# GpSimd multiplies the unit three back before it writes the next drive, not after it

## The chip, the cores and the metric

The kernel runs on one core of one Trainium2 chip. The metric is the device time of one execution in microseconds, lower is better.

## The reference, cut to what matters

A small language model tower over two sequences of 1,024 tokens: an embedding with a spectral part, a bidirectional Mamba block, a linear layer, a causal attention and a quantised MLP. The change lies in the Mamba block, whose core for each direction is this recurrence:

```python
dA = jnp.exp(dt[..., None] * A)
dBu = dt[..., None] * Bm[:, :, None, :] * u[..., None]

def step(h, ins):
    dA_t, dBu_t, C_t = ins
    h = dA_t * h + dBu_t
    y = jnp.einsum('bdn,bn->bd', h, C_t)
    return (h, y)
```

There are 512 inner channels, 16 states, and 1,024 time steps for each of the two sequences and two directions.

## The kernel before, in words

The recurrence is cut into 8 chunks (NCH) of 512 time steps. Chunks 0, 2, 4 and 6 open a pass (`opens_pass`); chunks 1, 3, 5 and 7 continue one. Each chunk is cut into 32 units, numbered i = 0 to 31: one state and one pair of 128-channel blocks. Units 0 to 15 are the first pair, 16 to 31 the second. A unit takes these steps, and every engine walks through the units in its own written order:

- SyncE loads the rows of B and C for the unit, broadcast to 128 partitions (`b_bc`, L446, and `c_bc`, L453). Each has four buffers. The load of C for unit n waits until unit n - 4 is weighed, and the load of B for unit n + 3 stands behind it in the queue. The load of B for unit n also waits for drive n - 4.
- GpSimd writes the drive, `dtu` times B, into one of seven `state` buffers (`drive`, L564). It waits until unit n - 7 is reduced.
- ScalarE writes the two decays (L1191) to PSUM (`decays`). Ahead of unit n's it waits until unit n - 2 is scanned or weighed. In a chunk that opens a pass it first copies the last column of unit n - 2 into `carry` (L1187).
- VectorE scans twice (L1523), one scan per channel block.
- The scanned state is weighed, that is multiplied with C. For 21 units of a chunk VectorE does it (L1530). For the other 11, units 0, 3, 6, 8, 11, 16, 19, 22, 24, 26 and 28, GpSimd does it in place (`weigh_here`, L583). `weigh_here` waits for both scans, and in a chunk that opens a pass also for ScalarE's carry copy of the unit, because it overwrites what the copy reads.
- TensorE reduces the weighed state (L770), a unit of GpSimd two units late.

In between each engine has side work for the next chunk (`side`). TensorE projects u (L701, i = 6 to 9 and 11 to 14), x, z (L709) and dt. ScalarE applies silu to u (L1134, i = 12 and 17) and to z (L1140), with table loads. GpSimd makes two `dtu` products (`make_dtu`, L555, behind drive 6 and in step 27), and in chunk 0 it normalises the last token group behind drive 7 (L529). VectorE gates the output at i = 1 and 17 (`take_y`, L1538). Below, D11 is the drive and W11 the weighing of unit 11 by GpSimd, and D0' is the first drive of the next chunk.

Of the kernel before, what the change touches and what calls it, by code (L numbers as in the profile page):

```python
# [70 lines left out]
DRIVE_LEAD = 3  # L71
# [5 lines left out]
def opens_pass(c):  # L77
    return c % CHUNKS_PER_SEQ == 0
# [6 lines left out]
def carries_before(c, i):  # L85
    return UNITS * (c // CHUNKS_PER_SEQ) + i


def unit(c, i):
    return UNITS * c + i  # L90


def on_pool(n):
    return n % NST in ON_POOL[n // NST % PAIRS]
# [21 lines left out]
def tower(nc, x, out):  # L116
    g = x.__getitem__
    ctx = ExitStack()
    with ctx:
# [234 lines left out]
        def chunk_start(c):  # L354
            b, _, h = CHUNKS[c]
            return b * SEQ + h * CHUNK

        def padded_start(c):
            b, _, h = CHUNKS[c]
            return b * PADDED + PAD + h * CHUNK  # L360
# [141 lines left out]
        def _(pool):  # L502
# [20 lines left out]
            def norm_last_group():  # L523

                i = GROUPS - 1
                pool.wait_ge(transposed, i - 1)
                pool.wait_ge(rstd_ready, i + 1)
                for p in range(GRP):
                    pool.tensor_scalar(norm2[:, i % 2, p, :], resid[:, GRP * i + p, :], meanvar[:, i, p, 0:1],  # L529
                                       rstd[:, i, 1, p:p + 1], ALU.subtract, ALU.mult).then_inc(pool_normed, 1)  # L530
# [19 lines left out]
            def make_dtu(c, pair):  # L550
                s = slot_of(c)
                pool.wait_ge(dt_ready, PAIRS * c + pair + 1)
                pool.wait_ge(u_ready, MI * c + 2 * pair + 2)
                need(pool, out_projected, 2 * (c - 1))
                pool.tensor_tensor(dtu_s[s][:, 2 * pair:2 * pair + 2, :], dt_s[s][:, 2 * pair:2 * pair + 2, :],  # L555
                                   u_s[s][:, 2 * pair:2 * pair + 2, :], ALU.mult).then_inc(dtu_ready, 1)

            def drive(c, i):
                n, pair = unit(c, i), i // NST
                r = n % B_RING  # L560
                pool.wait_ge(dtu_ready, PAIRS * c + pair + 1)
                pool.wait_ge(b_loaded[r], 16 * (n // B_RING + 1))
                wait_reduced(pool, n - RING)
                pool.tensor_tensor(state[:, n % RING, :, :], dtu_s[slot_of(c)][:, 2 * pair:2 * pair + 2, :],  # L564
                                   b_bc[:, r, :].unsqueeze(1).to_broadcast([P, 2, CHUNK]),
                                   ALU.mult).then_inc(drive_ready, 1)

            def first_drive():

                pool.wait_ge(b_loaded[0], 16)  # L570
                for m in range(2):
                    pool.wait_ge(dtu_half, m + 1)
                    ins = pool.tensor_tensor(state[:, 0, m, :], dtu_s[0][:, m, :], b_bc[:, 0, :], ALU.mult)
                    ins.then_inc(drive_ready if m else drive_half, 1)

            def weigh_here(n):
                r, h = n % C_RING, state[:, n % RING, :, :]
                c, i = divmod(n, UNITS)
                pool.wait_ge(scanned, 2 * (n + 1))
                if opens_pass(c):  # L580
                    pool.wait_ge(carried, carries_before(c, i) + 1)
                pool.wait_ge(c_loaded[r], 16 * (n // C_RING + 1))
                pool.tensor_tensor(h, h, c_bc[:, r, :].unsqueeze(1).to_broadcast([P, 2, CHUNK]),  # L583
                                   ALU.mult).then_inc(pool_weighed, 1)

            pool.wait_ge(fold_ready, 2)
            for c in range(NCH):
                for i in range(UNITS):
                    if unit(c, i) == 0:
                        first_drive()  # L590
                    else:
                        drive(c, i)
                    if i == 6:
                        make_dtu(c, 1)
                    if c == 0 and i == 7:
                        norm_last_group()
                    n = unit(c, i) - DRIVE_LEAD
                    if n >= 0 and on_pool(n):
                        weigh_here(n)
                    if c + 1 < NCH and i == UNITS - 5:  # L600
                        make_dtu(c + 1, 0)

# [1184 lines left out]
```

## Time and profile before

| | us |
|---|---|
| median of 3 runs | 1199.65 (1197.28 to 1202.25) |
| the profiled execution, its time | 1195.48 |
| its span, first to last instruction | 1193.7 |
| chunk loop, about | 53 to 954 |

Busy time over the span: TensorE 83%, VectorE 83%, GpSimd 75%, ScalarE 53%. The last 240 us are the linear, attention and MLP layers, in which GpSimd has little to do. In the chunk loop three engines are nearly full, so an engine's share says less than the place of its few idle times.

### The profile page before, as it was taken

Reading aid. Unit: us, or ns where it says so; the run is one execution under the profiler, and the core shown is the slowest. Engines: PE = TensorE matmul, PEld = TensorE weight load, DVE = VectorE, ACT = ScalarE, POOL = GpSimd, SP = SyncE. Lnnn points to the kernel's source line nnn. Section 1 sums busy time; section 2 is a strip of 40 time slices with the busy share of each in tenths; the row PEclk is TensorE's granted clock in tenths of the full one; section 3 lists DMA queues with packets and bytes.
Section 4 is the critical chain, followed back from the end, with each engine's and each line's share of the span. In section 5 each row is a group of like instructions: output and inputs, shape, how many; then the busy total and the mean of one; then the engine's idle time right before and its main releaser. Section 6 shows DMA issues by size and latency. Waiting matters only on the chain.

```text
span 1193.7 us, 13195 instructions
## 1 busy us (share of the span) xinstructions
PE 996.1 (83%) x4436; PEld 672.3 (56%) x4436; DVE 987.9 (83%) x1115; ACT 638.1 (53%) x1049; POOL 893.0 (75%) x419
## 2 busy tenths in 40 slices
PE   7679859986997799879968986997655688999998
PEld 5355547555655564665546554754554574656554
DVE  5888999899989989998999899989999985354131
ACT  3876764665467546655764566567634331323432
POOL 4599899889979998998899889969999743020000
PEclk8889868977996799789878987996786699999999
DMA  8235444445444454444454444434585200000011
GB/s 250 93 112 176 142 143 147 156 150 167 142 140 132 158 172 147 134 163 157 131 165 149 148 148 162 159 118 152 177 294 179 81 1 1 1 0 1 1 36 36
DMA packets 86031, 149.82 MB, mean 126 GB/s; under 512 B 12017, under 2 KB 17991, under 8 KB 85673
## 3 DMA queue, kind: packets, MB, share of 16 engines
q1 hardware_dynamic: 85132, 148.38, 37.8%
q8 instruction: 35, 0.57, 0.2%
q10 hardware_dynamic: 832, 0.60, 0.2%
q14 instruction: 32, 0.26, 0.1%
HBM read 146.33 MB, written 2.62 MB: 125 GB/s over the span
## 4 chain that ended last, share of the span: by engine, by line
PE 53%; DVE 20%; ACT 9%; issue 9%; POOL 4%; DMA 4%; SPq 1%; POOLq 0%; DVEq 0%; ACTq 0%
PE psum L701 16%; PE psum L770 11%; DVE psum L1523 10%; PE psum L1038 5%; PE psum L746 4%; DVE state L1530 4%; DMA b_bc<-bc_scratch 4%; DVE state L1523 3%; ACT psum L1191 3%; PE psum L965 3%; PE psum L941 2%; POOL state L564 2%; PE psum L1013 2%; PE psum L928 2%; PE psum L709 2%
## 5 line engine op out<-in xcount | busy, mean ns | idle before, releaser
L564 POOL TENSOR_TENSOR state<-dtu,b_bc 128x1024 f32<-128x1024 f32 x255 | 595.1, 2367 | 12.0 <-PE psum L770 11.7
L770 PE MATMUL psum<-ident,state 128*128 128x128 f32 x2048 | 326.4, 320 | 160.6 <-DVE state L1530 145.8
L770 PEld LDWEIGHTS psum<-ident,state 128*128 128x128 f32 x2048 | 287.5, 167 | 256.2 <-DVE state L1530 132.1
L1191 ACT ACTIVATE psum<-dt,a_neg 128x512 f32<-128x512 f32 x512 | 332.9, 683 | 175.9 <-DVE state L1530 133.4
L583 POOL TENSOR_TENSOR state<-state,c_bc 128x1024 f32<-128x1024 f32 x88 | 208.2, 2366 | 47.1 <-issue 19.8
L1523 DVE TENSOR_TENSOR_SCAN psum<-psum,carry,state 128x512 f32<-128x512 f32 x168 | 206.0, 1272 | 8.4 <-ACT psum L1191 8.4
L1523 DVE TENSOR_TENSOR_SCAN psum<-psum,state 128x512 f32<-128x512 f32 x168 | 195.8, 1211 | 18.5 <-ACT psum L1191 15.9
L1530 DVE TENSOR_TENSOR state<-psum,c_bc 128x1024 f32<-128x1024 f32 x168 | 205.6, 1224 | 5.3
L701 PE MATMUL psum<-normT,fold_w 128*128 128x512 f32 x448 | 201.4, 592 | 0.0
L701 PEld LDWEIGHTS psum<-normT,fold_w 128*128 128x128 f32 x448 | 80.5, 190 | 81.1 <-issue 81.1
L1523 DVE TENSOR_TENSOR_SCAN state<-psum,carry,state 128x512 f32<-128x512 f32 x88 | 107.8, 1267 | 4.3 <-ACT psum L1191 4.3
L1523 DVE TENSOR_TENSOR_SCAN state<-psum,state 128x512 f32<-128x512 f32 x88 | 102.5, 1206 | 0.9 <-POOL state L564 0.9
L709 PE MATMUL psum<-z_w,normT 128*128 128x512 f32 x128 | 72.1, 696 | 0.0
L746 PE MATMUL psum<-out_w,dtu 128*128 128x256 f32 x256 | 58.7, 382 | 5.5 <-ACT dtu L1172 5.5
L1187 ACT COPY carry<-psum 128x2 f32<-128x2 f32 x84 | 13.2, 158 | 88.5 <-DVE state L1530 88.3
L625 POOL TENSOR_TENSOR qT<-rope 128x512 f32<-128x512 f32 x4 | 5.1, 1268 | 70.6 <-DVE rope L1660 70.6
L1038 PE MATMUL psum<-xT,w 128*128 128x512 f32 x128 | 55.7, 593 | 0.8 <-ACT xT L1310 0.8
L746 PEld LDWEIGHTS psum<-out_w,dtu 128*128 128x128 f32 x256 | 47.4, 190 | 13.1 <-ACT dtu L1172 7.4
L1683 DVE TENSOR_TENSOR mlp_q<-psum,b_q 128x512 f16<-128x512 f32 x8 | 5.5, 692 | 52.8 <-PE psum L928 52.8
L730 PE MATMUL psum<-low,row_w 49*128 49x512 f32 x64 | 46.0, 855 | 2.4 <-DVE dt L1506 1.6
L1143 ACT ACT_TABLE_LOAD x32 | 41.1, 1283 | 0.6
L1038 PEld LDWEIGHTS psum<-xT,w 128*128 128x128 f32 x128 | 24.0, 190 | 29.8 <-issue 28.2
(137 smaller groups left out, 1084.0 us busy)
## 6 DMA issues: line engine op xcount, KB each, us to landing
b_bc<-bc_scratch SPq DMA_DIRECT2D x256, 256.0 KB, 3.6
c_bc<-bc_scratch SPq DMA_DIRECT2D x256, 256.0 KB, 3.6
w<-in_w SPq DMA_DIRECT2D x2, 1024.0 KB, 7.7
out<-resid SPq DMA_DIRECT2D x8, 256.0 KB, 2.2
conv_bc<-in_f_conv_w SPq DMA_DIRECT2D x1, 1024.0 KB, 9.3
conv_bc<-in_b_conv_w SPq DMA_DIRECT2D x1, 1024.0 KB, 9.0
proj_w<-in_proj_w SPq DMA_DIRECT2D x1, 654.5 KB, 5.7
ids<-in_ids SPq DMA_DIRECT2D x2, 256.0 KB, 5.9
```

The lines of the kernel that those rows point to most:

```text
L564: pool.tensor_tensor(state[:, n % RING, :, :], dtu_s[slot_of(c)][:, 2 * pair:2 * pair + 2, :], b_bc[:, r, :].unsqueeze(1).to_broadcast([P, ...
L583: pool.tensor_tensor(h, h, c_bc[:, r, :].unsqueeze(1).to_broadcast([P, 2, CHUNK]), ALU.mult).then_inc(pool_weighed, 1)
L701: mm = pe.matmul(dst, fold_w[:, d, k, tap, m * P:(m + 1) * P], normT[:, k, off:off + CHUNK], start=(tap == 0 and k == 0), stop=(tap == TAP ...
L709: mm = pe.matmul(dst, normT[:, k, off:off + P], z_w[:, d, k, :], start=(k == 0), stop=(k == KD - 1))
L730: mm = pe.matmul(dst, row_w[0:LOW + 1, d, m * P:(m + 1) * P], low[0:LOW + 1, :], start=True, stop=True)
L746: mm = pe.matmul(dst[:, t * DM:(t + 1) * DM], dtu_s[slot_of(c)][:, m, tb * P:(tb + 1) * P], out_w[:, d, m, :], start=(m == 0), stop=(m == ...
L770: mm = pe.matmul(y_block(t, m2), state[:, n % RING, m2, t * P:(t + 1) * P], ident[:, :], is_transpose=True, start=(opens and t % 2 == 0 an ...
L1038: mm = pe.matmul(bank[2 + n % 4], w1[:, k, m * P:(m + 1) * P], x_[:, k, :], start=(k == 0), stop=(k == KD - 1))
L1143: act.preload_act_table_set("natural_log_exp_and_others")
L1191: act.activation(banks[:, m2, :], dt_s[slot_of(c)][:, m, :], ACT.Exp, scale=a_neg[:, d, q, m:m + 1]).then_inc(decay_ready, 1)
L1523: dve.tensor_tensor_scan(to, a, h, start, ALU.mult, ALU.add).then_inc(scanned, 1)
L1530: dve.tensor_tensor(state[:, n % RING, :, :], slot_banks(n), c_bc[:, r, :].unsqueeze(1).to_broadcast([P, 2, CHUNK]), ALU.mult).then_inc(we ...
```

## The change

In each step GpSimd's call of `weigh_here` for the unit three back moves from behind the drive (and behind `make_dtu(c, 1)` and `norm_last_group` where these stand) to ahead of the drive. Nothing else is changed.

```diff
             for c in range(NCH):
                 for i in range(UNITS):
+
+                    n = unit(c, i) - DRIVE_LEAD
+                    if n >= 0 and on_pool(n):
+                        weigh_here(n)
                     if unit(c, i) == 0:
                         first_drive()
                     else:
                         drive(c, i)
...
                     if c == 0 and i == 7:
                         norm_last_group()
-                    n = unit(c, i) - DRIVE_LEAD
-                    if n >= 0 and on_pool(n):
-                        weigh_here(n)
                     if c + 1 < NCH and i == UNITS - 5:
                         make_dtu(c + 1, 0)
```

GpSimd's rows in chunk 0 from D4 on, before (the last row is W6). L564 are drives, L583 weighings, L555 is `dtu`, L529 the normalising:

```order
L564 TENSOR_TENSOR state<-dtu,b_bc 128x1024 x3
L555 TENSOR_TENSOR dtu<-dt,u 128x1024
L583 TENSOR_TENSOR state<-state,c_bc 128x1024
L564 TENSOR_TENSOR state<-dtu,b_bc 128x1024
L529 TENSOR_SCALAR norm<-resid,meanvar,rstd 128x256 x4
L564 TENSOR_TENSOR state<-dtu,b_bc 128x1024 x2
L583 TENSOR_TENSOR state<-state,c_bc 128x1024
```

The same place of the changed kernel, from D3 to W6:

```order
L564 TENSOR_TENSOR state<-dtu,b_bc 128x1024 x3
L583 TENSOR_TENSOR state<-state,c_bc 128x1024
L564 TENSOR_TENSOR state<-dtu,b_bc 128x1024
L555 TENSOR_TENSOR dtu<-dt,u 128x1024
L564 TENSOR_TENSOR state<-dtu,b_bc 128x1024
L529 TENSOR_SCALAR norm<-resid,meanvar,rstd 128x256 x4
L564 TENSOR_TENSOR state<-dtu,b_bc 128x1024
L583 TENSOR_TENSOR state<-state,c_bc 128x1024
```

W3 now stands ahead of D6 and of `dtu`, and W6 ahead of D9.

GpSimd's rows of the second half of chunk 0 (every chunk but the last has the same), before: W16, D20 to D22, W19, D23 to D25, W22, D26, D27, W24, `dtu`, D28, D29, W26.

```order
L583 TENSOR_TENSOR state<-state,c_bc 128x1024
L564 TENSOR_TENSOR state<-dtu,b_bc 128x1024 x3
L583 TENSOR_TENSOR state<-state,c_bc 128x1024
L564 TENSOR_TENSOR state<-dtu,b_bc 128x1024 x3
L583 TENSOR_TENSOR state<-state,c_bc 128x1024
L564 TENSOR_TENSOR state<-dtu,b_bc 128x1024 x2
L583 TENSOR_TENSOR state<-state,c_bc 128x1024
L555 TENSOR_TENSOR dtu<-dt,u 128x1024
L564 TENSOR_TENSOR state<-dtu,b_bc 128x1024 x2
L583 TENSOR_TENSOR state<-state,c_bc 128x1024
```

In the changed kernel: W16, D19 to D21, W19, D22 to D24, W22, D25, D26, W24, D27, `dtu`, D28, W26, and then D29 as the first of two drives.

```order
L583 TENSOR_TENSOR state<-state,c_bc 128x1024
L564 TENSOR_TENSOR state<-dtu,b_bc 128x1024 x3
L583 TENSOR_TENSOR state<-state,c_bc 128x1024
L564 TENSOR_TENSOR state<-dtu,b_bc 128x1024 x3
L583 TENSOR_TENSOR state<-state,c_bc 128x1024
L564 TENSOR_TENSOR state<-dtu,b_bc 128x1024 x2
L583 TENSOR_TENSOR state<-state,c_bc 128x1024
L564 TENSOR_TENSOR state<-dtu,b_bc 128x1024
L555 TENSOR_TENSOR dtu<-dt,u 128x1024
L564 TENSOR_TENSOR state<-dtu,b_bc 128x1024
L583 TENSOR_TENSOR state<-state,c_bc 128x1024
L564 TENSOR_TENSOR state<-dtu,b_bc 128x1024 x2
```

From W16 to D29 there were 15 instructions ahead of D29, and there are 17 now, with D19 and W26 added. The orders of the other engines are the same.

## Rows read from the trace of the kernel before

**Rows 1.** The page, parts 1 and 4: busy time, and shares of the chain.
```profile
PE 996.1 (83%) x4436; PEld 672.3 (56%) x4436; DVE 987.9 (83%) x1115; ACT 638.1 (53%) x1049; POOL 893.0 (75%) x419
PE 53%; DVE 20%; ACT 9%; issue 9%; POOL 4%; DMA 4%; SPq 1%; POOLq 0%; DVEq 0%; ACTq 0%
```
**Rows 2.** Timeline of GpSimd, chunk 4: start us, us, what, [idle before <-releaser].
```profile
555.22 2.35 POOL L583 TENSOR_TENSOR state<-state,c_bc 128x1024 f32<-128x1024 f32 x1 [4.33 <-PE psum L770]
...
574.21 2.36 POOL L583 TENSOR_TENSOR state<-state,c_bc 128x1024 f32<-128x1024 f32 x1 [5.05 <-issue]
...
608.94 2.34 POOL L583 TENSOR_TENSOR state<-state,c_bc 128x1024 f32<-128x1024 f32 x1
...
618.19 6.98 POOL L564 TENSOR_TENSOR state<-dtu,b_bc 128x1024 f32<-128x1024 f32 x3
```
**Rows 3.** Timeline of ScalarE, the same chunk: carry copies of units 3, 11, 16.
```profile
524.75 0.20 ACT L1187 COPY carry<-state 128x2 f32<-128x2 f32 x1
...
554.89 0.19 ACT L1187 COPY carry<-state 128x2 f32<-128x2 f32 x1
...
573.88 0.20 ACT L1187 COPY carry<-state 128x2 f32<-128x2 f32 x1
```
**Rows 4.** Timeline of VectorE: chunk 3's unit 0; chunk 4; chunk 5's unit 0.
```profile
396.79 2.46 DVE L1523 TENSOR_TENSOR_SCAN state<-psum,carry,state 128x512 f32<-128x512 f32 x2 [1.11 <-ACT psum L1191]
...
539.36 2.32 DVE L1523 TENSOR_TENSOR_SCAN psum<-psum,state 128x512 f32<-128x512 f32 x2
...
555.91 2.35 DVE L1523 TENSOR_TENSOR_SCAN psum<-psum,state 128x512 f32<-128x512 f32 x2 [3.72 <-ACT psum L1191]
...
572.75 1.23 DVE L1538 TENSOR_TENSOR zT<-psum,zT 128x1024 f32<-128x1024 f32 x1 [1.73 <-PE psum L770]
...
610.40 2.32 DVE L1523 TENSOR_TENSOR_SCAN psum<-psum,state 128x512 f32<-128x512 f32 x2
...
622.07 2.46 DVE L1523 TENSOR_TENSOR_SCAN state<-psum,carry,state 128x512 f32<-128x512 f32 x2 [1.07 <-ACT psum L1191]
```
**Rows 5.** Timeline of TensorE, the same chunk, around the reduction of unit 26.
```profile
600.98 3.67 PE L770 MATMUL psum<-ident,state 128*128 128x128 f32 x16 [2.80 <-DVE state L1530]
...
611.34 1.97 PE L770 MATMUL psum<-ident,state 128*128 128x128 f32 x8 [2.65 <-POOL state L583]
...
618.87 1.91 PE L770 MATMUL psum<-ident,state 128*128 128x128 f32 x16
```
**Rows 6.** Timelines of GpSimd and VectorE, chunk 5: W22; units 24, 29.
```profile
703.57 2.37 POOL L583 TENSOR_TENSOR state<-state,c_bc 128x1024 f32<-128x1024 f32 x1 [0.34 <-DVE state L1523]
708.47 2.45 DVE L1523 TENSOR_TENSOR_SCAN state<-psum,carry,state 128x512 f32<-128x512 f32 x2
723.93 2.44 DVE L1523 TENSOR_TENSOR_SCAN psum<-psum,carry,state 128x512 f32<-128x512 f32 x2
```
**Rows 7.** Timelines of GpSimd, TensorE and ScalarE, chunk 0, steps 4 to 8.
```profile
74.66 2.36 POOL L583 TENSOR_TENSOR state<-state,c_bc 128x1024 f32<-128x1024 f32 x1 [2.62 <-PE psum L770]
79.30 4.86 POOL L529 TENSOR_SCALAR norm<-resid,meanvar,rstd 128x256 f32<-128x256 f32 x4
84.21 0.44 PE L682 MATMUL psum<-ident,norm 128*128 128x128 f32 x2 [0.77 <-POOL norm L529]
86.57 5.75 PE L701 MATMUL psum<-normT,fold_w 128*128 128x512 f32 x13
84.69 1.45 ACT L1117 ACTIVATE normT<-psum,affine 128x512 f32<-128x512 f32 x2 [0.74 <-PE psum L682]
```
**Rows 8.** Timelines of GpSimd and VectorE, chunk 7: W22; unit 29.
```profile
924.54 2.36 POOL L583 TENSOR_TENSOR state<-state,c_bc 128x1024 f32<-128x1024 f32 x1 [0.33 <-DVE state L1523]
942.93 2.44 DVE L1523 TENSOR_TENSOR_SCAN psum<-psum,carry,state 128x512 f32<-128x512 f32 x2
```
**Rows 9.** Line L583 in the whole trace: duration ns min/median/max; page part 6, a load.
```profile
L583 POOL TENSOR_TENSOR state<-state,c_bc x88: 2337/2362/2422, 60.5 to 945.4; 128x1024 f32<-128x1024 f32 x88
b_bc<-bc_scratch SPq DMA_DIRECT2D x256, 256.0 KB, 3.6
```

## The prediction

> **What bounds the kernel now.** I read the page first, then the timelines of the engines over one chunk of each kind. The page says only that TensorE, VectorE and GpSimd are all nearly full, and that the chain that ended last runs 53% through TensorE, 20% through VectorE and 4% through GpSimd [rows 1]. The timelines say where. Chunks 4 and 5 repeat as 2 and 3, and as 6 and largely 7. In each chunk there are two stretches.
>
> From about step 3 to step 17 TensorE runs without a pause, because the u projections stand in it. ScalarE waits for them before silu, VectorE waits for ScalarE at unit 13 (555.91) for 3.72 us, and for the reduction at the gate of step 17 for 1.73 us [rows 4]. A delay of VectorE or GpSimd in units 4 to 12 is swallowed by that 3.72 us.
>
> From step 17 to step 1 of the next chunk VectorE is the bound. It scans and weighs back to back, and TensorE waits for it [rows 5]. A stall of VectorE there moves the rest of the kernel.
>
> GpSimd is idle in chunk 4 at two places only: 4.33 us before W11 and 5.05 us before W16 [rows 2]. The releaser named there is not the true one. W11 starts at 555.22 and W16 at 574.21, each just behind ScalarE's copy `carry<-state`, which ends at 555.08 and 574.08 [rows 3]. Chunk 4 opens a pass, so `weigh_here` waits for this copy, and the copy stands behind silu, which waits for TensorE. From W16 on GpSimd never pauses until the next chunk: 19 instructions begin from 574.21 to 618.19 [rows 2], 43.98 / 19 = 2.315 us each.
>
> **The change part by part.** No instruction is added or removed. W(p) and D(p+3) change places for all 88 weighings. Where GpSimd doesn't wait, W comes one instruction (2.3 us) earlier, and the drive one instruction later. Where W had to wait, W cannot come earlier. The drive that used to fill the time before the wait now stands behind it, and everything behind it is late by one more instruction.
>
> *Second half of an opening chunk.* D19 used to be done before the wait for W16. W16 still begins at 574.21. Before, D29 was finished 15 instructions later, 574.21 + 15 x 2.315 = 608.94, which is when W26 began [rows 2]. Unit 29 was scanned at 610.40 [rows 4], so the slack was 1.46 us. Now D19 and W26 both stand ahead of D29: 574.21 + 17 x 2.315 = 613.57, and VectorE is late by 613.57 - 610.40 = 3.17 us in all. D27, and D19 by a little, stall it earlier, but those are within this sum, since all hang on the same GpSimd sequence. D30 and D31 come no later than the delayed scans want them. W26 is preceded by 15 instructions both before and after, so it begins at 608.94 as before, and the z projection behind its reduction [rows 5] is no earlier. What is given back is VectorE's idle time of 1.07 us before the next unit 0, at 622.07 [rows 4], which lay in ScalarE's shadow. So 3.17 - 1.07 = **2.1 us** for each of chunks 0, 2, 4 and 6, **8.4 us**. If ScalarE is late as well, the bound is 3.17 each, 12.7. If nothing is given up, it is 0.
>
> *First half of an opening chunk.* W3 must now wait for a carry copy that D6 and `dtu` covered, and D14 stands behind W11. The copy of unit 3 ends at 524.95 [rows 3]. W3, D6, `dtu`, D7, D8, W6 and D9 follow: 525.05 + 7 x 2.315 = 541.25, for the scan of unit 9 at 539.36 [rows 4], so VectorE falls 1.9 us behind there, the most in this half. D14 ends at 555.22 + 2 x 2.315 = 559.85, some tenths late at most. The 3.72 us at unit 13 and the 1.73 us at the gate of step 17 [rows 4] take both. Cost **0**. Were that cover gone, it would be some 2 us in each of three chunks.
>
> *Chunks that continue a pass.* W waits for the scans alone. Up to W22 the drives stay ahead of the scans when the swaps are followed through the timeline. W22 waits for its scan (703.57). W24 needs the scan of unit 24, 708.47 + 2.45 = 710.92, so it begins at 711.0 [rows 6]. Then W24, D27, `dtu`, D28, W26 and D29: 711.0 + 6 x 2.315 = 724.9, for a scan at 723.93 [rows 6]. **1.0 us** for each of chunks 1, 3 and 5, **3.0 us**. In chunk 7 nothing is prepared for a next chunk, so there is one instruction less: W22 at 924.54, then 8 instructions to the end of D29, 924.54 + 8 x 2.315 = 943.06, for a scan at 942.93 [rows 8]: **0.2 us** with the release.
>
> *Chunk 0, beginning.* W3 waited 2.62 us, until 74.66, for a carry copy, and then came D7 and the normalising at 79.30 [rows 7]. Now D6 and `dtu` stand behind W3. The normalising begins two instructions later, at 79.30 + 4.63 = 83.9, and ends at 88.8. TensorE transposes its last tile when it ends (84.21), ScalarE copies (84.69 to 86.14), and the first u projection begins at 86.57 [rows 7]. It will begin at 86.14 + 4.63 + 0.1 = 90.9. That is the head of TensorE's full stretch, so **4.3 us** arrive in full. If the scans already held it up by something else the lower bound is 0; the upper is two instructions, 4.63.
>
> *Loads.* C's buffer of a GpSimd unit is freed when W ends, never later than before. B's load for unit n waits for drive n - 4, which may be 2.3 us later. It lands in 3.6 us [rows 9], and the drive that reads it stands three instructions, 6.9 us, behind its release. Cost 0, and 3.3 us of cover remain.
>
> Sum: 8.4 + 3.0 + 0.2 + 4.3 = **15.9 us**. On the profiled execution that is 1195.48 + 15.9 = 1211.4, with a span of 1209.6. This execution lies 4.2 us under the median of the runs; from the median it is 1215.6. I take **1214**.
>
> GpSimd's durations might not stay as they are, for it now multiplies beside other VectorE instructions. The 88 weighings took 2337 to 2422 ns, median 2362, whatever VectorE did beside them [rows 9], so the sum leaves them as they are. If all took the longest, 60 ns more, the 17 instructions to D29 would add 1.0 us in four chunks and the 6 to 8 in the others 0.4 us, some 6 us in all. The Trainium skill (GPSIMD Engine Reference, 1. Specifications) says that GpSimd's SBUF interfaces are shared with VectorE, with contention from VectorE instructions in a 2-port mode or with two SBUF inputs. In this trace the spread of 85 ns is all that could be such contention.
>
> **The rivals.**
>
> *No measurable change.* GpSimd catches up, and only the head of chunk 0 costs: 1195.5 + 4.3 = 1199.8, or 1204 from the median. For it: the last chunk has almost nothing to lose, and TensorE's stretch swallows much. Against it: GpSimd has no idle time behind W16 in which to catch up [rows 2]. W16 would have to begin 3.17 us earlier, and it hangs on silu and TensorE.
>
> *Faster.* An earlier W26 lets TensorE reduce it earlier; it waited 2.65 us for exactly this [rows 5]. The z projection, silu and the decay of the next unit 0 follow, and VectorE's 1.07 us vanish four times: 1195.5 - 4.3 = 1191.2. It decides only if D29 has over 4.63 us of slack where the rows give 1.46, or if W16's wait is over an instruction earlier.
>
> *Slower than the sum.* GpSimd's instructions stretch as worked out above, +6, or TensorE's clock falls more often. Sixteen matmuls of L770 took 3.67 us behind an idle time of 2.80, and 1.91 in a busy stretch [rows 5]; one such place more on the chain in each of 7 chunks would be 7 x 1.76 = 12.3 us. From 1211.4: 1217 to 1224.
>
> That the change doesn't do what it says is excluded: GpSimd's order does change, the others' doesn't.
>
> **How the numbers follow.** My forecast, slower by 9 to 22 us, has 0.72. No measurable change has 0.13, faster 0.06, slower than the sum 0.09. The likeliest gives 1214. The range goes down to 1203 for the first rival, and for the case that opening chunks give back more than 1.07, and up to 1222 for a part of the last. A measurement of this kernel can tell about 0.5%, 6 us. Slower by over that is 0.72 + 0.09 and a little of the first rival's upper edge, 0.82; within it 0.13; faster 0.05.
>
> **What would show each step.** In the profile after: W16 of opening chunks still begins directly behind a carry copy, with some 7 us of idle time before it (5.05 + 2.3), and W11 with 6.6. VectorE waits for `POOL state L564` at units 19, 27 and 29 of opening chunks, together about 3.2 us, and at unit 29 of the others, about 1 us. Its 1.07 us wait for ScalarE is gone. From chunk 3's first scan to chunk 5's the distance was 622.07 - 396.79 = 225.3 us [rows 4] and will be 228.4. The first u projection begins near 90.9. The tail from the last scan on takes as long as before. It would be wrong if `weigh_here`'s wait for the carry copy moved, if ScalarE or TensorE fell behind in the second half too, so that the 1.07 us isn't given back, or if stalls in units 7 to 12 delayed the reductions that TensorE's full stretch needs.

## The result, and the profile after

The changed kernel takes 1214.36 us at the median (1213.74 to 1214.94, 4 runs), the kernel before 1198.47 (1194.99 to 1202.25, 4 runs). The ratio is 1.0139, 95% interval 1.0113 to 1.0165: slower by 1.4%, or 16 us. The prediction said 1214, slower. The profiled execution has a span of 1212.8 us against 1193.7, which is 19.1 more.

The page of the changed kernel, parts 1 and 5 (busy time; then a group of instructions with mean ns and the idle time before it, with its releaser). A line number is one higher below the inserted lines.

```profile
PE 1004.5 (83%) x4436; PEld 677.0 (56%) x4436; DVE 986.6 (81%) x1115; ACT 637.5 (53%) x1049; POOL 893.4 (74%) x419
...
L1524 DVE TENSOR_TENSOR_SCAN psum<-psum,state 128x512 f32<-128x512 f32 x168 | 196.2, 1214 | 33.6 <-POOL state L564 20.9
...
L1524 DVE TENSOR_TENSOR_SCAN state<-psum,state 128x512 f32<-128x512 f32 x88 | 102.5, 1206 | 5.1 <-POOL state L564 5.1
```

VectorE's and GpSimd's busy times are within 1.3 us of before [rows 1]. Their operations did not become slower; VectorE waits for GpSimd's drives. TensorE's busy time is 8.4 us higher, for a reason given below. The two groups show 26.0 us of it, where the same two had 3.6 before.

The timeline of GpSimd in chunk 4, of the changed kernel: W11, D14 to D18, W16, D19 to D21, and then W26, D29 and D30. It answers to [rows 2].

```profile
568.44 2.36 POOL L583 TENSOR_TENSOR state<-state,c_bc 128x1024 f32<-128x1024 f32 x1 [2.32 <-PE psum L771]
570.75 11.63 POOL L564 TENSOR_TENSOR state<-dtu,b_bc 128x1024 f32<-128x1024 f32 x5
587.42 2.36 POOL L583 TENSOR_TENSOR state<-state,c_bc 128x1024 f32<-128x1024 f32 x1 [5.04 <-issue]
589.75 6.99 POOL L564 TENSOR_TENSOR state<-dtu,b_bc 128x1024 f32<-128x1024 f32 x3
...
622.18 2.34 POOL L583 TENSOR_TENSOR state<-state,c_bc 128x1024 f32<-128x1024 f32 x1
624.48 4.67 POOL L564 TENSOR_TENSOR state<-dtu,b_bc 128x1024 f32<-128x1024 f32 x2
```

ScalarE's carry copies of units 11 and 16 in the same chunk, of the changed kernel. They end at 568.30 and 587.29, and W11 and W16 begin 0.14 and 0.13 us behind them, as before.

```profile
568.11 0.19 ACT L1188 COPY carry<-state 128x2 f32<-128x2 f32 x1
...
587.10 0.19 ACT L1188 COPY carry<-state 128x2 f32<-128x2 f32 x1
```

The timeline of VectorE in chunk 4 of the changed kernel: the gate of step 17, units 19, 27 and 29, and unit 0 of chunk 5. It answers to [rows 4].

```profile
585.97 1.23 DVE L1539 TENSOR_TENSOR zT<-psum,zT 128x1024 f32<-128x1024 f32 x1 [1.23 <-PE psum L771]
...
592.14 2.34 DVE L1524 TENSOR_TENSOR_SCAN state<-psum,state 128x512 f32<-128x512 f32 x2 [0.30 <-POOL state L564]
...
617.62 2.35 DVE L1524 TENSOR_TENSOR_SCAN psum<-psum,state 128x512 f32<-128x512 f32 x2 [0.76 <-POOL state L564]
...
626.87 2.35 DVE L1524 TENSOR_TENSOR_SCAN psum<-psum,state 128x512 f32<-128x512 f32 x2 [2.27 <-POOL state L564]
...
637.42 2.45 DVE L1524 TENSOR_TENSOR_SCAN state<-psum,carry,state 128x512 f32<-128x512 f32 x2
```

VectorE waits at units 19, 27 and 29 for 0.30 + 0.76 + 2.27 = 3.33 us, where 3.17 were forecast. The 1.07 us ahead of the next unit 0 are gone, because VectorE itself is late there.

To see where the 19.1 us arose I cut the loop at VectorE's 16 gates (`take_y`, at step 1 and step 17 of the chunks). "First half" is from the gate at step 1 to that at step 17, when TensorE is full; "second half" is from step 17 to the next step 1, when VectorE is the bound. The differences between the trace after and that of before, in us:

| stretch | difference |
|---|---|
| up to the gate of step 17 in chunk 0 (122.12 to 126.02) | +3.9 |
| second halves of chunks 0, 2, 4, 6 | +2.09, +2.41, +2.13, +2.13 |
| second halves of chunks 1, 3, 5 | +1.48, +0.84, +0.82 |
| chunk 7, first half and rest | +0.35, +0.63 |
| first halves of chunks 1 to 6 | +2.13, +2.03, +0.24, -1.90, -1.78, +0.07 |
| behind the loop | +1.5 |

The first four lines come to 3.9 + 8.8 + 3.1 + 1.0 = 16.8 us. They were forecast as 15.9. The last two lines, +0.8 and +1.5, were not.

Where the first halves differ by about 2 us, TensorE's granted clock does. These rows are six microseconds of chunk 1 behind the gate of step 1, at the same place of the program: before, and then after (columns: stretch, length, busy us and count of each engine, granted clock, DMA share, GB/s).

```profile
186.00:192.00 6.00, 5.33 (x31) 4.58 (x30) 5.93 (x6) 3.24 (x6) 6.00 (x4) 1.00 0.08 28
```

```profile
192.00:198.00 6.00, 5.32 (x17) 4.10 (x16) 5.70 (x5) 3.21 (x6) 6.00 (x4) 0.58 0.50 128
```

Before, TensorE was granted the full clock, 2.4 GHz, in this stretch. After, it was mostly at 1.2 GHz. The same 16 matmuls of `out_project`, before and then after:

```profile
187.08 3.72 PE L746 MATMUL psum<-out_w,dtu 128*128 128x256 f32 x16 [0.68 <-ACT dtu L1172]
```

```profile
193.37 5.54 PE L747 MATMUL psum<-out_w,dtu 128*128 128x256 f32 x16 [0.68 <-ACT dtu L1173]
```

That is 1.82 us more, and all of TensorE's full stretch stands behind them. In chunks 4 and 5 it went the other way, a few instructions earlier: `out_project` took 3.72 us in both kernels there, but the reduction just ahead of it was faster after the change. In chunk 4, before and then after:

```profile
519.92 3.67 PE L770 MATMUL psum<-ident,state 128*128 128x128 f32 x16 [1.14 <-DVE state L1530]
```

```profile
535.05 1.97 PE L771 MATMUL psum<-ident,state 128*128 128x128 f32 x16 [0.63 <-DVE state L1531]
```

Behind the loop, one stretch of 30 us was granted 0.94 on average instead of 1.00; before, and then after:

```profile
985.10:1015.10 30.00, 24.87 (x87) 14.80 (x87) 17.90 (x48) 5.72 (x12) 10.00 (x8) 1.00 0.00 1
```

```profile
1002.70:1032.70 30.00, 25.47 (x83) 14.90 (x82) 16.48 (x43) 5.24 (x10) 10.02 (x8) 0.94 0.00 0
```

The 1.5 us stand in the eight matmuls of its first q projection, before and then after:

```profile
988.74 3.67 PE L1013 MATMUL psum<-xT,wq 128*128 128x512 f32 x8 [2.58 <-issue]
```

```profile
1006.32 5.23 PE L1014 MATMUL psum<-xT,wq 128*128 128x512 f32 x8 [2.57 <-issue]
```

### The profile page after: what moved, and what is told of

Its sections match the earlier page's. It is cut to its first block and busy times, and to the rows that moved or that the text cites. A ratio compares the mean times of both kernels' runs of the same rounds, so it can differ in the third digit from the quotient of the medians.

```text
span 1212.8 us, 13195 instructions
## 1 busy us (share of the span) xinstructions
PE 1004.5 (83%) x4436; PEld 677.0 (56%) x4436; DVE 986.6 (81%) x1115; ACT 637.5 (53%) x1049; POOL 893.4 (74%) x419
## 3 DMA queue, kind: packets, MB, share of 16 engines
HBM read 146.33 MB, written 2.62 MB: 123 GB/s over the span
## 5 line engine op out<-in xcount | busy, mean ns | idle before, releaser
L564 POOL TENSOR_TENSOR state<-dtu,b_bc 128x1024 f32<-128x1024 f32 x255 | 595.5, 2362 | 6.4 <-PE psum L771 6.3
L771 PE MATMUL psum<-ident,state 128*128 128x128 f32 x2048 | 330.1, 323 | 168.2 <-DVE state L1531 161.6
L583 POOL TENSOR_TENSOR state<-state,c_bc 128x1024 f32<-128x1024 f32 x88 | 207.5, 2358 | 71.8 <-issue 27.8
L1524 DVE TENSOR_TENSOR_SCAN psum<-psum,state 128x512 f32<-128x512 f32 x168 | 196.2, 1214 | 33.6 <-POOL state L564 20.9
L710 PE MATMUL psum<-z_w,normT 128*128 128x512 f32 x128 | 69.4, 673 | 0.0
L747 PE MATMUL psum<-out_w,dtu 128*128 128x256 f32 x256 | 62.4, 400 | 5.5 <-ACT dtu L1173 5.5
L747 PEld LDWEIGHTS psum<-out_w,dtu 128*128 128x128 f32 x256 | 50.0, 201 | 14.8 <-ACT dtu L1173 8.0
L731 PE MATMUL psum<-low,row_w 49*128 49x512 f32 x64 | 44.5, 830 | 2.3 <-DVE dt L1507 1.6
```

The lines of the kernel that those rows point to most:

```text
L710: mm = pe.matmul(dst, normT[:, k, off:off + P], z_w[:, d, k, :], start=(k == 0), stop=(k == KD - 1))
L731: mm = pe.matmul(dst, row_w[0:LOW + 1, d, m * P:(m + 1) * P], low[0:LOW + 1, :], start=True, stop=True)
L747: mm = pe.matmul(dst[:, t * DM:(t + 1) * DM], dtu_s[slot_of(c)][:, m, tb * P:(tb + 1) * P], out_w[:, d, m, :], start=(m == 0), stop=(m == ...
L771: mm = pe.matmul(y_block(t, m2), state[:, n % RING, m2, t * P:(t + 1) * P], ident[:, :], is_transpose=True, start=(opens and t % 2 == 0 an ...
L1524: dve.tensor_tensor_scan(to, a, h, start, ALU.mult, ALU.add).then_inc(scanned, 1)
```

## The experiments

All kernels but the last three decide with a function `ahead(c, i)` whether the weighing of the unit three back stands ahead of the drive of step i or behind it. With `return True` it is the changed kernel, with `return False` the one before:

```diff
+            def ahead(c, i):
+                return ...
+
             for c in range(NCH):
                 for i in range(UNITS):
+                    n = unit(c, i) - DRIVE_LEAD
+                    if n >= 0 and on_pool(n) and ahead(c, i):
+                        weigh_here(n)
...
-                    n = unit(c, i) - DRIVE_LEAD
-                    if n >= 0 and on_pool(n):
+                    if n >= 0 and on_pool(n) and not ahead(c, i):
                         weigh_here(n)
```

**head_only** moves one call: W3 of chunk 0.

```diff
+                return c == 0 and i == 6
```

> Only one call moves: in step 6 of chunk 0 W3 is ahead of D6 and dtu; everything else is as before. Theory A (late drives behind a wait, followed by 2.315 us an instruction): the normalising begins some 4.6 us later and the head of TensorE's full stretch some 3 to 4.6 us later (the trace after shows 89.52 for 86.57, and the gate of step 17 at 126.02 for 122.12), and nothing gives it back: +3.9 us, 1199 on a profile of 1195.5. Rival (the loss after the change comes mostly from the clock or from the second halves, the head is absorbed by the full stretch): gate of step 17 of chunk 0 within 1 us of 122.1, no change in time.

Measured: ratio to before 1.0049 (1.0023 to 1.0074); span 1198.3, +4.6. The gate of step 17 in chunk 0 is at 126.23 (+4.11). Every later half is within 0.25 us of before, and most within 0.1. GpSimd's timeline of this kernel in chunk 0 shows W3, D6, `dtu`, D7 and the normalising:

```profile
73.39 2.36 POOL L583 TENSOR_TENSOR state<-state,c_bc 128x1024 f32<-128x1024 f32 x1 [6.30 <-issue]
75.70 2.36 POOL L564 TENSOR_TENSOR state<-dtu,b_bc 128x1024 f32<-128x1024 f32 x1
78.01 2.37 POOL L555 TENSOR_TENSOR dtu<-dt,u 128x1024 f32<-128x1024 f32 x1
80.33 2.36 POOL L564 TENSOR_TENSOR state<-dtu,b_bc 128x1024 f32<-128x1024 f32 x1
82.67 4.85 POOL L529 TENSOR_SCALAR norm<-resid,meanvar,rstd 128x256 f32<-128x256 f32 x4
```

The wait is 6.30 us long instead of 2.62 [rows 7], and nothing gives the delay of the normalising back. One moved call costs 4 us.

**no_head** is the whole change without that call.

```diff
+                return not (c == 0 and i == 6)
```

> The whole change except step 6 of chunk 0. Theory A: first gate of step 17 within 0.5 us of 122.1, then the same growth per chunk as after the change, so +12 us (after's +15.9 less 3.9; with one or two stretches at the low clock more or less, 9 to 14). Rival (head's delay is absorbed): as after, +16.

Measured: 1.0141 (1.0121 to 1.016); span 1208.6, +14.9. The first gate is at 122.11, as before. The second halves are +2.11, +2.11, +2.12, +2.11 in the opening chunks and +0.85, +0.81, +0.79 in the others. The first halves are +0.1 to +0.35, and the part behind the loop +1.59. In the profile this is the cleanest sum: without the head, 8.45 + 2.45 + 1.0 = 11.9 us, as expected. The whole runs don't settle the 4 us of the head. The ratio is no lower than the 1.0139 of the changed kernel; against that kernel's second set of runs (after_again, 1.0173) it is lower by 3.8 us, but the intervals overlap. The profiles tell these 4 us.

**open19** moves only W16 ahead of D19, in the four opening chunks.

```diff
+                return opens_pass(c) and i == 19
```

> Only W16 ahead of D19, in the four chunks that open a pass. Theory A: D29 ends at W16 + 16 x 2.315, 0.85 us later than its scan was; VectorE's idle time of 1.07 us at the next unit 0 takes all of it: 0 us (-0.3 to +0.8). W26 is one instruction later, though, so the z projection and silu come later too: if they set the next unit 0, up to 2.3 us each, +9. Rival (each swap across a wait costs in proportion, half of 2.1 each): +4 us.

Measured: 1.0091 (1.0074 to 1.0108). The second halves of the opening chunks are +1.56, +2.58, +2.91 and +1.36, together 8.4. The first term of the expectation, 0 us, was wrong, and its second, the z projection, right in kind: it allowed for up to 2.3 us each, and one chunk lost 2.9. TensorE's reduction of unit 26 in chunk 4 of this kernel, which waits for GpSimd, and then VectorE, unit 29 and the next unit 0:

```profile
625.05 1.97 PE L775 MATMUL psum<-ident,state 128*128 128x128 f32 x8 [4.08 <-POOL state L583]
...
627.34 2.35 DVE L1528 TENSOR_TENSOR_SCAN psum<-psum,state 128x512 f32<-128x512 f32 x2 [1.01 <-POOL state L564]
636.40 2.46 DVE L1528 TENSOR_TENSOR_SCAN state<-psum,carry,state 128x512 f32<-128x512 f32 x2 [1.95 <-ACT psum L1196]
```

VectorE waits less for the drive (1.01), but then 1.95 us for ScalarE. W26 is one instruction late here, and TensorE's z projection, silu and the decay of the next unit 0 stand behind it. So D29 and W26 both hang on GpSimd, and whichever is late costs. The profile of this kernel is also late by 6.8 us when the loop begins (first scan at 59.81 instead of 53.01), where its order is that of before, and the first halves of chunks 1 and 2 are -1.81 and +1.95.

**open19_29** adds W26 ahead of D29.

```diff
+                return opens_pass(c) and i in (19, 29)
```

> W16 ahead of D19 and W26 ahead of D29, in the four chunks that open a pass. Theory A: these two are the whole cost of their second halves: from the gate of step 17 to the next gate of step 1 in those chunks 56.1 to 56.4 us for 54.05, so +8.4 us. Rival (contention or clock all over the chunk): well under half of it, +0 to 3 us.

Measured: 1.0097 (1.0075 to 1.0119). The second halves of the opening chunks are +2.07, +2.06, +2.09 and +2.11, 8.3 us in all: those of the changed kernel, but for the 2.41 of its chunk 2. The other four calls of those halves, W19, W22, W24 and W28, add nothing. Against open19 the second moved call costs nothing: it gives W26 back its time and takes it from D29. Five of its stretches outside these halves differ from before by 1.5 us or more: up to the first gate +4.34 (the first scan has 3.66 of it), the first halves of chunks 1, 3 and 5 by -1.80, -1.79 and +2.33, and +1.50 behind the loop.

**late16** has nothing of the change. It takes the wait ahead of W16 as an opening and puts D20 into it.

```diff
+                    if opens_pass(c) and i == 19:
+                        pass
+                    elif n >= 0 and on_pool(n) and not ahead(c, i):
+                        weigh_here(n)
+                    if opens_pass(c) and i == 20:
+                        weigh_here(n - 1)
```

> The order of before, but in the four chunks that open a pass D20 fills part of the wait ahead of W16 (W16 one step later); nothing of the change is in it. Theory A (GpSimd never catches up behind the wait for W16's carry copy, and W26 sets the z projection, silu and the next unit 0): W26 and D29 come 2.3 us earlier, VectorE's idle time of 1.07 us at the next unit 0 vanishes, second halves of chunks 0, 2, 4 and 6 are 1.0 us shorter than 54.05, -4 us in all. Rival (ScalarE or TensorE set the next unit 0 by themselves): no change.

Measured: 1195.46 us at the median (1192.06 to 1200.66, 10 runs); ratio 0.9975 (0.9952 to 0.9998), the lowest ratio of all and just clear of 1. The second halves of the opening chunks are -1.19, -0.55, -0.51 and -0.38. VectorE's wait at the unit 0 of chunk 5 is shorter but not gone, 0.58 us after 1.07:

```profile
620.94 2.46 DVE L1532 TENSOR_TENSOR_SCAN state<-psum,carry,state 128x512 f32<-128x512 f32 x2 [0.58 <-ACT psum L1200]
```

So the direction is right and the size is 2.6 us in all where 4 were expected. These halves are not enough to call the kernel faster: its profiled execution is 0.6 us longer than before, with +1.3 up to the first gate, -1.80 and +1.93 in the first halves of chunks 1 and 2, and +1.45 behind the loop.

**fill16** does both: D20 ahead of W16, and W26 ahead of D29.

```diff
+                return opens_pass(c) and i == 29
```

> As late16 (D20 ahead of W16 in the opening chunks), and W26 ahead of D29 there, as in the change. Theory A: W26 starts 4.6 us earlier and D29 when it did before, 608.95 in the time of before: second halves -1.0 us, -4 us in all, no more than late16, because the idle time was 1.07. Rival (the earlier weighing gains more than the idle time): clearly below late16, -8 us.

Measured: ratio 0.9983 (0.9966 to 1.0001). The second halves of the opening chunks are -1.17, -1.09, -1.17 and -1.19: the whole idle time of 1.07 us, each time, and hardly more. So the 0.58 us that late16 left hung on W26 too, which is one instruction earlier here. The first halves have +2.33 in chunk 1, +2.18 in chunk 5 and -1.93 in chunk 6, and the first gate is 4.0 us late, so 4.6 us of gain are hardly seen in the time. This is the swap of the change itself, made where the drive has room for it.

**waits_kept** is the changed order, but W3, W11 and W16 of the opening chunks stay behind their drives.

```diff
+                return not (opens_pass(c) and i in (6, 14, 19))
```

> The changed order, but W3, W11 and W16 of the chunks that open a pass stay behind their drives as before. Theory A: head of chunk 0 as before (0); second halves of the opening chunks: W26 2.3 us earlier, D29 one instruction later and 0.85 us late, together -0.2 us each; chunks 1, 3, 5 +0.8 each and chunk 7 +0.6 as in the trace after: +2 us in all. Rival (the swaps at the units without a carry wait cost too): +2 us in every second half, +8 or more.

Measured: 1.0135 (1.0112 to 1.0159), far from the +2 us expected. Second halves: +1.11, +1.06, +1.31, +1.48 in the opening chunks, +1.11, +1.21, +1.40 in the others, where 0.8 were expected. GpSimd in chunk 2, W22 of this kernel:

```profile
370.75 2.37 POOL L583 TENSOR_TENSOR state<-state,c_bc 128x1024 f32<-128x1024 f32 x1 [1.21 <-DVE psum L1528]
```

My expectation left out a wait. Now that W16 was early enough, GpSimd reached W22 before unit 22 was scanned and waited 1.21 us, with D25 and everything else behind it. VectorE then waited 2.17 us at unit 29. The rest of the loss in its profile lies elsewhere: +4.1 up to the first gate, of which the first scan already has 3.5, -1.94 in the first half of chunk 2, +2.30, +2.20 and +2.10 in those of chunks 4 to 6, where `out_project` took 5.6 to 5.8 us, and +1.57 behind the loop.

**waits_kept2** leaves W22 behind D25 too.

```diff
+                return not (opens_pass(c) and i in (6, 14, 19, 25))
```

> As waits_kept, but W22 too stays behind D25 in the opening chunks. There it had come ahead of its scan and waited 1.2 us. Theory A: GpSimd then waits at W24 alone, by tenths, D29 is one instruction and those tenths late, and the second halves of chunks 0, 2, 4 and 6 are 54.05 + 0.0 to 0.4 us, where waits_kept had +1.1 to +1.5; the others +0.8 and chunk 7 +0.6. Rival (each W ahead of its drive costs the same, wait or not): +0.9 at most less than before, so they stay near +1.0.

Measured: ratio 1.0014 (0.9997 to 1.003), no difference that can be told. Second halves of the opening chunks +0.20, +0.21, +0.42, +0.21, of the others +0.83, +1.23, +0.79, near what was expected. They come to 3.9 us, a little more than the upper end of the interval, 3.6 us. So 7 of the 11 swaps in an opening chunk cost next to nothing as long as the other four stay as they were.

**after_again** is the changed kernel once more.

> The changed kernel once more, unchanged. Theory A (order): the gate of step 17 of chunk 0 and the second halves repeat to 0.2 us (+3.9; +2.1 in opening chunks, +0.8 in the others). Theory C (TensorE's clock): the first halves, +2.1 and +2.0 in chunks 1 and 2 and -1.9 and -1.8 in chunks 4 and 5, and the +1.5 behind the loop, fall elsewhere this time. Rival (the order sets those too): they repeat in place.

Measured: 1.0173 (1.0145 to 1.0202), median 1216.23. The head and the second halves repeat (+4.12; +2.08, +2.36, +2.08, +2.10; +1.44, +0.80, +0.78). But the first halves repeat too, in place: +2.17, +2.07, +0.29, -1.90, -1.78, +0.16, and +1.61 behind the loop. Theory C, that they fall elsewhere, is not borne out. In two of two profiles of this kernel the clock fell and rose at the same places. The order alone does not set them: no_head has the same order from chunk 1 on and reaches these chunks 4 us earlier, and its first halves are within 0.35 us of before.

**delay1** and **delay3** ask whether it needs the changed order. VectorE has two and six products more ahead of the first drive.

```diff
+            for spare in (dtu_0[:, 2, :], dtu_0[:, 3, :]):
+                dve.tensor_tensor(spare, dt_s[0][:, 0, :], u_s[0][:, 0, :], ALU.mult)
             for m in range(2):
                 dve.tensor_tensor(dtu_s[0][:, m, :], dt_s[0][:, m, :], u_s[0][:, m, :], ALU.mult).then_inc(dtu_half, 1)
```

> The order of before everywhere; VectorE does two products of 128x512 more ahead of the first drive (results overwritten later), so the chunk loop begins 1.3 us later. Theory D (the first halves of the chunks take 58.75 us or some 2 us more or less by when TensorE's clock falls and rises against the loop, and a shift of the loop is enough to change it): the time changes by more than 1.3 us, or by less, in steps of about 2 us in single chunks, with no wait for GpSimd added. Rival (only the changed order costs in first halves): +1.3 us, all halves within 0.3 us of before.

> As delay1 with six products, so the loop begins 3.9 us later. Theory D: again steps of about 2 us in single first halves, in other chunks than with delay1, in all between 0 and 10 us beside the 3.9. Rival: +3.9 us and all halves as before.

Measured: delay1 1.0022 (0.9992 to 1.0051), delay3 1.0023 (1.0009 to 1.0037). With delay1 every half is within 0.25 us of before, so theory D isn't borne out there; its profile began the loop 11.5 us late instead of 1.3, and its 10 runs reach from 1195.96 to 1208.02. With delay3 the loop begins 3.3 us late, the first half of chunk 1 is -1.82 and that of chunk 2 +1.92, with GpSimd's order untouched. The second is again `out_project`, with 5.46 us in this kernel where before had 3.72:

```profile
302.32 5.46 PE L746 MATMUL psum<-out_w,dtu 128*128 128x256 f32 x16 [0.68 <-ACT dtu L1172]
```

A shift of the loop can therefore be enough, and doesn't have to be. What decides it stays open.

## Why the prediction was right, and where it was off

*Bound and mechanism.* The two stretches of a chunk, the waits of W11 and W16 for the carry copy, and the loss by drives that now stand behind a wait all appeared as described. The waits at units 19, 27 and 29 are the named ones.

*The number.* That 1214 lies 0.4 us from the median of the first runs is luck. It was chosen between 1211.4 and 1215.6 without a working. The stretches that the sum is about came to 16.8 us where it had 15.9, and the profile is 19.1 longer, with 2.3 us that no term of the sum covers. In the second set of runs the changed kernel was at 1216.23 against 1196.45, 19.8 us.

*Opening chunks, second half.* Forecast 2.1 each; measured 2.09 to 2.41, and 2.06 to 2.12 in open19_29 and no_head. The count of 17 instructions gives D29 its end: from 587.42, 17 x 2.315 = 39.36 leads to 626.78, and unit 29 was scanned from 626.87. The count also held for the part that was given back, 3.33 - 1.07 = 2.26. What the text did not see is that W26 carries as much as D29; open19 showed it. In the change itself it made no difference, since W26 kept its place there.

*Opening chunks, first half.* Forecast: no cost, swallowed ahead of unit 13. VectorE's wait at unit 9 of chunk 4 was 1.09 us and not 1.9. It did cost nearly nothing: in no_head these halves are +0.12 to +0.15.

*Chunks that continue a pass.* Forecast 1.0 each; 0.84 and 0.82 in chunks 3 and 5 and 1.48 in chunk 1, with 0.79 to 0.85 in no_head. In chunk 1 VectorE also waited 0.54 us for `dt`, behind a projection (L731) that took TensorE 3.78 us where it took 3.29 in no_head. The wait at unit 29 was 1.01 us:

```profile
738.28 2.47 DVE L1524 TENSOR_TENSOR_SCAN psum<-psum,carry,state 128x512 f32<-128x512 f32 x2 [1.01 <-issue]
```

*Chunk 7.* Forecast 0.2, measured 1.0. This term was too small: 0.35 in the first half and 0.63 after it. The wait at unit 29 was 0.21 us, as forecast. At the last gate VectorE waited 1.51 us for TensorE where it had waited 1.19, which the prediction did not have. The 0.35 of the first half are TensorE's: its four transposes ahead of `out_project` took 1.06 us where they had taken 0.71.

*Head of chunk 0.* The term was forecast as 4.3 and measured as 3.9 to 4.1. The order cost what was forecast, and two terms of TensorE that were not forecast nearly cancel. These rows of the changed kernel show the last transpose, ScalarE's copy and the first u projection; they answer to [rows 7].

```profile
87.45 0.44 PE L683 MATMUL psum<-ident,norm 128*128 128x128 f32 x2 [0.77 <-POOL norm L529]
87.93 1.45 ACT L1118 ACTIVATE normT<-psum,affine 128x512 f32<-128x512 f32 x2 [5.37 <-PE psum L683]
89.52 7.98 PE L702 MATMUL psum<-normT,fold_w 128*128 128x512 f32 x16
```

The projection begins at 89.52, not 90.9, because W3 itself began at 73.28, 1.38 us earlier than I had kept it. The loop began 0.26 us earlier, and the z projection, which silu and then the carry copy wait for, was 1.11 us shorter. Before and then after:

```profile
67.67 4.71 PE L709 MATMUL psum<-z_w,normT 128*128 128x512 f32 x8
```

```profile
67.41 3.60 PE L710 MATMUL psum<-z_w,normT 128*128 128x512 f32 x8
```

From W3 to the first u projection it was 86.57 - 74.66 = 11.91 us and is 89.52 - 73.28 = 16.24: 4.33 more. Then 16 matmuls of that projection took 7.98 us; before they took 7.03:

```profile
86.57 7.03 PE L701 MATMUL psum<-normT,fold_w 128*128 128x512 f32 x16
```

So 4.33 - 1.38 + 0.95 = 3.9 us. The granted clock was 0.67 before and 0.88 after from 66 to 72 us, and 1.00 and 0.89 from 90 to 96 us. Whether the slower u projection comes with the moved call is open: it has 8.0 to 8.1 us in head_only and after_again, 7.03 in no_head, but 8.4 to 8.7 in several kernels that leave this call in its place.

*What would show it.* One sign was wrong. I had written that the idle time ahead of W16 would grow to some 7 us and that ahead of W11 to 6.6. They are 5.04 and 2.32. Between W11 and W16 there are five drives before and after; D14 came in and D19 went out, so this gap cannot grow. Between W3 and W11 there is one more than before, with D6 and `dtu` in and D14 out, so the gap ahead of W11 shrank. The time was lost earlier, at W3, which waited 1.48 us in chunk 4 and 6.13 in chunk 0. The cost of D19 stays the same, since it hangs on where W16 begins. The distance from chunk 3's first scan to chunk 5's was forecast as 228.4 and is 226.6, because the first half of chunk 4 was 1.9 us shorter.

*The rivals.* GpSimd's instructions did not stretch: the weighings took 2358 ns on average against 2366 before. By the Trainium skill (GPSIMD Engine Reference, 1. Specifications) GpSimd shares its SBUF interfaces with VectorE. The prediction looked for contention in GpSimd's durations alone and called their spread all that there could be; on VectorE's side the traces do show it, at one place in chunk 0. `shift`, of 128x4 elements and with two inputs in SBUF, took 2.38 us before, and ended when the drive beside it did. After, GpSimd had nothing to do there:

```profile
67.37 2.38 DVE L1451 SCALAR_TENSOR_TENSOR shift<-meanvar,rstd 128x4 f32<-128x4 f32 x1
```

```profile
67.09 0.15 DVE L1452 SCALAR_TENSOR_TENSOR shift<-meanvar,rstd 128x4 f32<-128x4 f32 x1
```

It costs nothing here, since VectorE waits for ScalarE at unit 5 in both kernels.

The clock rival happened in part, in both directions: +0.8 us over the first halves and +1.5 behind the loop in the profile, beside -1.11 and +0.95 in the head and some 0.9 in the second halves of chunks 1 and 2, by the distance to no_head. The Trainium skill (TensorE: Matmul & The Clock Gate, What's actually happening) names 2.4 and 1.2 GHz as the two levels. A granted clock of 1.00 in most stretches and of 0.50 in others, as from 176.16 to 182.16 us before, agrees. The gain by an earlier W26 was real, though only where D29 had room: late16 and fill16 have it.

## What to carry to other kernels

When an engine's queue has a wait in it, work that stands ahead of the wait is free as long as it fits in, and work that a swap puts behind it is paid for as far as the next deadline has no slack. Count the instructions from where the wait ends to the next deadline, before and after, for each product that someone needs. The same swap of two instructions cost 4 us at one place, 2 us at another and next to nothing at seven of eleven, so try such an order place by place and not in every step.

## What the runs showed of the hardware that was not expected

TensorE's granted clock made stretches of identical instructions differ by 1.8 to 2.3 us a chunk, in both directions: the 16 matmuls of `out_project` took 3.72 us or 5.5. In two profiles of the changed kernel the pattern was the same to 0.1 us, and a mere shift of the loop (delay3) could change it. A VectorE instruction of 128x4 elements with two inputs in SBUF took 2.38 us in all ten profiles in which GpSimd had another drive to write beside it, and 0.15 us in the three in which it had none. The part ahead of the loop varied more than the effects under study: the first scan was at 53 us in some profiles and at 56 to 60 in others of kernels with the same order up to there. Effects of 1 to 4 us in this kernel are therefore told by halves of chunks in the trace, and hardly by the total time.
